# Splitting the weights into two parts on ScalarE and VectorE in halves, with a list of pieces of its own for each engine

## The edit

- GpSimd no longer splits MLP weights, nor the second and third QKV matrix. ScalarE now casts the upper part and VectorE subtracts for the lower part, each in two halves of a matrix (24 pieces `("ws", r, i, half)`), and a `qs` of those two QKV matrices likewise. The first QKV matrix is still cast by VectorE and subtracted by GpSimd.
- `ORDER` (TensorE), `VECTOR_ORDER`, `SCALAR_ORDER` and `POOL_ORDER` are now four literal lists. On TensorE the second block's patches `("c", 1)` stand behind `x`, `k`, `q`, `vt` of block 0, not ahead of them; mixing `W`, values `v`, projections and hidden pieces stand in other places throughout.
- At the start, the first QKV matrix is loaded ahead of the second half of x; positions, constants and bias rows are loaded in parts (`pos0`, `pos1`, `ident`, `const`, `conv_b`, `brows`), and each engine waits for its part where it first needs it. ScalarE's and VectorE's split of the second block's patches is a piece `cs` of the lists, in its place on ScalarE behind `x` of block 0.
- `IDLE` has 85 useless matmuls where it had 80, in other places, and they write to other banks in `T` and `W`.

```diff
-    o = [("qs", 0), ("c", 0), ("c", 1), ("x", 0, 0), ("x", 0, 1), ("k", 0, 0), ("q", 0, 0), ("vt", 0, 0)]
+ORDER = [
+    ("c", 0), ("x", 0, 0), ("k", 0, 0), ("q", 0, 0), ("vt", 0, 0), ("c", 1), ("S", 0, 0, 0), ("S", 0, 0, 1),
+    ("x", 0, 1), ("T", 0, 0, 0), ("v", 0, 0, 0), ("S", 0, 0, 2), ("k", 0, 1), ("W", 0, 0, 0), ("T", 0, 0, 1),
...
+    ("h", "V1", 1, 0), ("h", "V1", 1, 1), ("h", "V1", 1, 2), ("s", "F", 1), ("h", "V2", 1, 0), ("h", "V2", 1, 1),
+    ("h", "V2", 1, 2), ("s", "V1", 1), ("s", "V2", 1),
+]
+VECTOR_ORDER = [
+    ("qs", 0), ("c", 0), ("x", 0, 0), ("cs",), ("k", 0, 0), ("c", 1), ("x", 0, 1), ("W", 0, 0, 0), ("W", 0, 0, 1),
...
+SCALAR_ORDER = [
+    ("x", 0, 0), ("cs",), ("k", 0, 0), ("q", 0, 0), ("vt", 0, 0), ("E", 0, 0, 0), ("x", 0, 1), ("E", 0, 0, 1),
...
+POOL_ORDER = [
+    ("qs", 0), ("k", 0, 0), ("vt", 0, 0), ("c", 1), ("k", 0, 1), ("p", 0, 0), ("k", 1, 0), ("nh", "a", 0),
...
 IDLE = {
-    ("gate", 0): 2, ("cb", 0): 2, ("cb", 1): 1, ("x", 1, 0): 3, ("x", 1, 1): 3, ("x", 5, 1): 3, ("k", 1, 0): 2,
...
+    ("k", 0, 0): 2, ("T", 0, 1, 0): 1, ("W", 0, 1, 1): 5, ("q", 1, 0): 1, ("vt", 1, 0): 1, ("O", 0, 1): 1,
...
+        def halved(w, half):
+            n = w.shape[1] // 2
+            return w[:, half * n:(half + 1) * n, :]
...
                 if i >= 2:
-                    sp.wait_ge(ws_hi, i - 1)
-                    sp.wait_ge(ws_lo, i - 1)
+                    sp.wait_ge(ws_hi, 2 * (i - 1))
+                    sp.wait_ge(ws_lo, 2 * (i - 1))
...
             for t in range(BTILES):
                 load(f"x{t}", xp_sb[:, 0, t, :, :], x[:, 0, t, :, :])
+            load("qkv0", qkv_sb[0][:], qkv0)
             load(f"x{BTILES}", xp_sb[:, 1, :, :, :], x[:, 1, :, :, :])
-            load("qkv0", qkv_sb[0][:], qkv0)
+            load("pos1", pos_sb[:, bt(1), :], pos[:, bt(1), :])
+            load("brows", brows_sb[:], brows.partition_broadcast(128))
...
             def transpose_probs(a, b, t):
                 n = pair_no(a, b, t)
-                if ("T", a, b, t) in IDLE:
-                    pe.wait_ge(shifted, n)
-                    idle(("T", a, b, t), R[:, (n + 1) % 2, :])
                 if n >= 1:
                     pe.wait_ge(pt_ready, n)
+                    idle(("T", a, b, t), R[:, 2, :])
...
+            def weight_upper(r, i, half):      # ScalarE
+                if half == 0:
+                    act.wait_ge(raw_loaded[i], 16 * (r + 1))
+                    wait_slot_free(act, r, i)
+                A(halved(w_parts[r % 2][i][0], half), halved(raw[i], half), ACT.Copy).then_inc(ws_hi, 1)
...
-            def weight_upper(r, i):            # VectorE
-                dve.wait_ge(raw_loaded[i], 16 * (r + 1))
-                wait_slot_free(dve, r, i)
-                v.tensor_copy(w_parts[r % 2][i][0], raw[i][:]).then_inc(ws_hi, 1)
+            def weight_lower(r, i, half):
+                dve.wait_ge(ws_hi, 2 * CAST_NO["ws", r, i] + half + 1)
+                hi, lo = [halved(p, half) for p in w_parts[r % 2][i]]
+                v.tensor_tensor(lo, halved(raw[i], half), hi.bitcast(F32), ALU.subtract).then_inc(ws_lo, 1)
...
-            def weight_lower(r, i):            # GpSimd
-                pool.wait_ge(ws_hi, SPLIT_NO["ws", r, i] + 1)
-                hi, lo = w_parts[r % 2][i]
-                g.tensor_tensor(lo, raw[i][:], hi.bitcast(F32), ALU.subtract).then_inc(ws_lo, 1)
```

More of the change, by code:

```diff
@@ L76 @@
 NORM_BEHIND = {("M", 0): "ln2", ("M", 1): "ln2", ("E3", 0): "b", ("E3", 1): "b", ("F", 0): "d", ("V2", 1): "d"}
[L79 to L98, removed]
@@ L157 @@
-ORDER = _order()
+ORDER = [
[30 rows of a table added]
+]
+VECTOR_ORDER = [
[29 rows of a table added]
+]
+SCALAR_ORDER = [
[27 rows of a table added]
+]
+POOL_ORDER = [
[5 rows of a table added]
+]
 SPLIT_X = [p[1:] for p in ORDER if p[0] == "x" and p[1] != X_OF[2]]
 BOTH_X = [x for x in SPLIT_X if x[0] in (1, 3, 5, 6)]
[L163 to L188, removed]
@@ L191, in _scalar_order @@
[L191 to L203, removed]
-IDLE = {
[5 rows of a table removed]
+SPLIT_A = [0, 1, 3]
+CAST_NO = {("ws", r, i): 2 * r + i for r in range(len(ROUNDS)) for i in range(2)}
+IDLE = {
[6 rows of a table added]
 }
@@ L246, in _numbered @@
     return {p: i for i, p in enumerate([p for p in ORDER if p[0] == kind])}
-HIDDEN_NO, SECOND_NO, SPLIT_NO, VALUES_NO = _numbered("h"), _numbered("s"), _numbered("ws"), _numbered("v")
+HIDDEN_NO, SECOND_NO, VALUES_NO = _numbered("h"), _numbered("s"), _numbered("v")
 NORMS = {"a": 2, "ln2": 1, "b": 1, "c": 2, "n2": 1, "d": 1}
@@ L254 @@
 _at = 0
-for _p in [p for p in ORDER if p[0] in ("n", "nh")]:
+for _p in [p for p in VECTOR_ORDER if p[0] in ("n", "nh")]:
     _at += BTILES
@@ L265 @@
 SECOND_BANKS["s", "V1", 1] = 0
-RESIDUAL_AT = {("c", 0): ("A0", 0), ("c", 1): ("A0", 1)}
+RESIDUAL_AT = {("vt", 0, 0): ("A0", 0), ("c", 1): ("A0", 1)}
 for _b in range(2):
@@ L274 @@
     RESIDUAL_AT[("n", "n2", _b)] = ("F", _b)
-RESIDUAL_NO = {RESIDUAL_AT[p]: i for i, p in enumerate([p for p in ORDER if p in RESIDUAL_AT])}
+RESIDUAL_NO = {RESIDUAL_AT[p]: i for i, p in enumerate([p for p in POOL_ORDER if p in RESIDUAL_AT])}
 def tower(nc, x, conv_w, pos, qkv0, proj0, inw, outw, mw1, mw2, ew1, ew2, eb2, gw, qkv2, proj2, qkv3, proj3,
@@ L304, in tower @@
         const_sb = sb("const_sb", [128, NCONST])
+        conv_b = sb("conv_b", [TILE, DIM])
         ident = const_sb[:, ID_AT:ID_AT + 128]
@@ L395, in row @@
             return brows_sb[0:parts, i * DIM:(i + 1) * DIM].unsqueeze(1).broadcast_to([parts, n, DIM])
-        LOADS = [f"x{t}" for t in range(BTILES + 1)] + ["conv_w0", "conv_w1", "pos", "brows", "const", "cols", "gcols", "qkv0", "qkv1", "qkv2", "qkv3", "proj0",
-                 "proj1", "proj2", "proj3", "hcols", "gw", "eb2"]
+        LOADS = [f"x{t}" for t in range(BTILES + 1)] + ["conv_w0", "conv_w1", "conv_b", "pos0", "pos1", "ident", "brows", "const", "cols", "gcols", "qkv0", "qkv1", "qkv2",
+                 "qkv3", "proj0", "proj1", "proj2", "proj3", "hcols", "gw", "eb2"]
         loaded = {n: sem("loaded_" + n) for n in LOADS}
@@ L558, in patches @@
             def patches(b):
+                claim(("c", b))
                 if b == 0:
@@ L582, in tokens_to_channels @@
                 src = {0: H, 1: NRM, 2: Y, 3: NRM, 4: H, 5: NRM, 6: NRM}[k]
+                if k == 0:
+                    pe.wait_ge(loaded["ident"], 16)
                 claim(turn)
                 if k == 0:
-                    pe.wait_ge(loaded["const"], 16)
                     wait_emptied(pe, ("c", b))
@@ L607, in project @@
                         pe.wait_ge(xs_lo, 2 * (SPLIT_X.index((X_OF[a], b)) + 1))
-                        pe.wait_ge(qs_hi, SPLIT_A.index(a) + 1)
-                        pe.wait_ge(qs_lo, SPLIT_A.index(a) + 1)
+                        pe.wait_ge(qs_hi, 2 * SPLIT_A.index(a) + 2)
+                        pe.wait_ge(qs_lo, 2 * SPLIT_A.index(a) + 2)
                 g = gbanks((n, a, b), HALF, BLOCK)
@@ L686, in mix @@
                 n = pair_no(a, b, t)
-                idle(("W", a, b, t), R[:, 0, :])
-                pe.wait_ge(pt_ready, n + 1)
-                if t % 2 == 0:
-                    wait_emptied(pe, ("v", a, b, t // 2))
                 if t == 0:
@@ L696, in mix @@
                     pe.wait_ge(o_ready, n)
+                idle(("W", a, b, t), R[:, 3, SLOT:])
+                pe.wait_ge(pt_ready, n + 1)
+                if t % 2 == 0:
+                    wait_emptied(pe, ("v", a, b, t // 2))
                 for s in range(2):
@@ L720, in hidden @@
                 if i == 0:
-                    pe.wait_ge(ws_hi, 2 * r + 1)
-                    pe.wait_ge(ws_lo, 2 * r + 1)
+                    pe.wait_ge(ws_hi, 4 * r + 2)
+                    pe.wait_ge(ws_lo, 4 * r + 2)
                     n = SPLIT_X.index(({"M": 2, "F": 6, "V1": 6, "V2": 6}.get(rnd, 3), b)) + 1
@@ L749, in second @@
                     idle(("s", rnd, b), R[:, first_bank, :])
-                pe.wait_ge(ws_hi, 2 * r + 2)
-                pe.wait_ge(ws_lo, 2 * r + 2)
+                pe.wait_ge(ws_hi, 4 * r + 4)
+                pe.wait_ge(ws_lo, 4 * r + 4)
                 h = HIDDEN_NO["h", rnd, b, HK // 2 - 1] + 1
@@ L898, in channels @@
                 whole, upper = XT[:, :, bc(b)], XH[:, :, bc(b)]
+                if (k, b) == (1, 0):
+                    act.wait_ge(loaded["gcols"], 16)
                 if k in GAINS and (k, b) not in BOTH_X:
@@ L965, in values_of @@
                 wait_full(act, turn)
+                if (a, b, j) == (0, 0, 0):
+                    wait_emptied(act, ("c", 1))
+                    act.wait_ge(loaded["const"], 16)
+                    act.wait_ge(loaded["brows"], 16)
                 src = gslots(turn, GK, 4).rearrange("p i (g c) -> p i g c", g=GROUPS)
@@ L1006, in gelu, with qkv_upper @@
                     A(dst, tmp, ACT.Copy).then_inc(hid_hi, 1)
+            def qkv_upper(a, half):
+                if half == 0:
+                    act.wait_ge(loaded[f"qkv{a}"], 16)
```

(89 more changed lines are left out.)

## What the kernel has to compute

```python
h = tok(x)                      # 16x16 patches @ conv_w + conv_b + pos_emb
h = ln(h + attn0(h))            # weights (1 + A + A*A/2) / sum, no exp
# L0 ffn
x = ln1(h)-attention (softmax, 12 heads), residual
x = x + gelu(x @ mlp_w1 + b1) @ mlp_w2 + b2             # 192 -> 768 -> 192
xm = ln2(x); logits = xm @ gate_w.T + gate_b; gates = softmax(top2(logits))
x = x + sum_e comb[e] * (gelu(xm @ exp_w1[e] + exp_b1[e]) @ exp_w2[e] + exp_b2[e])   # 4 experts, dense
h = ln(h + x)
h = ln(h + single_head_attention(h))                    # softmax over 36 keys, scale 1/sqrt(192)
# L1 ffn: attention and MLP; the second half of the images sums three branches
# (channels kept: 192, 96, 64) weighted by gumbel_weights
h = ln(h + ffn1(h))
```

## The kernel as it stood

| what | value |
|---|---|
| time, median of 3 runs | 341.99 us (341.43 to 342.8) |
| profiled execution: own time, span | 342.03 us, 340.2 us |
| busy: TensorE (matmul) | 302.6 us, 89% |
| busy: VectorE | 203.5 us, 60% |
| busy: ScalarE | 150.5 us, 44% |
| busy: GpSimd | 106.3 us, 31% |
| chain that ended last | PE 61%, DVE 18%, ACT 8%, issue 7%, DMA 3%, POOL 3% |
| TensorE busy in 0-20, 20-40, 40-60, 60-80 us | 15.86, 16.92, 17.98, 17.32 us |
| TensorE busy in 80-160 us (four stretches of 20) | 18.35, 18.75, 17.91, 18.45 us |
| TensorE busy in 160-240 us | 18.58, 20.00, 19.47, 18.87 us |
| TensorE busy in 240-320 us | 17.21, 18.06, 17.32, 18.02 us |
| TensorE busy in 320-341 us | 13.50 us |
| granted clock below 1.00 | 160-180: 0.83; 240-260: 0.64; 260-280: 0.94; 300-320: 0.91; 320-341: 0.84 |

### Profiler output for the unedited kernel

The page is one execution under the profiler, slowest core; times in us unless marked ns, Lnnn a source line. Parts: engine busy times, 40 slices in busy tenths (PEclk is TensorE's granted clock), DMA queues, the critical chain, the costliest instruction groups (busy, mean ns, idle before and its releaser), DMA issues.

```text
span 340.2 us, 6650 instructions
## 1 busy us (share of the span) xinstructions
PE 302.6 (89%) x2696; PEld 267.6 (79%) x2696; DVE 203.5 (60%) x448; ACT 150.5 (44%) x304; POOL 106.3 (31%) x72
## 2 busy tenths in 40 slices
PE   8688899897899988989899999998699897979992
PEld 6685768676688888979799998887568676869991
DVE  2552546787654568398444547466634769363884
ACT  2236636546485354174234534513423455704530
POOL 0081273414522233036842424321601403040011
PEclk9999999999999999999699999999955999997996
DMA  7950020120204002022211200110000000000001
GB/s 239 377 181 0 2 94 4 27 108 0 94 2 139 2 2 93 2 70 94 69 34 61 71 2 26 28 35 20 0 0 2 1 2 2 1 2 0 2 12 42
DMA packets 6558, 16.53 MB, mean 49 GB/s; under 512 B 1116, under 2 KB 3616, under 8 KB 6528
## 3 DMA queue, kind: packets, MB, share of 16 engines
q1 hardware_dynamic: 5584, 14.13, 12.9%
q10 hardware_dynamic: 944, 1.97, 1.8%
HBM read 15.22 MB, written 0.88 MB: 47 GB/s over the span
## 4 chain that ended last, share of the span: by engine, by line
PE 61%; DVE 18%; ACT 8%; issue 7%; DMA 3%; POOL 3%; SPq 0%; POOLq 0%; DVEq 0%; ACTq 0%
PE G L636 6%; PE R L663 5%; PE R L545 5%; PE R L547 5%; PE R L546 5%; DVE keys L1187 5%; PE R L699 3%; DMA keys<-in_x 3%; PE G L552 3%; ACT hid_tmp L994 3%; DVE NRM L1121 3%; PE G L534 3%; PE G L647 2%; PE G L556 2%; PE G L553 2%
## 5 line engine op out<-in xcount | busy, mean ns | idle before, releaser
L994 ACT ACTIVATE hid_tmp<-G,hcols_sb 128x288 f32<-128x288 f32 x84 | 37.2, 495 | 65.4 <-PE G L556 57.7
L1467 POOL TENSOR_TENSOR w_parts<-raw_w,w_parts 128x1536 fp32r<-128x1536 f32 (+1 forms) x12 | 38.2, 3181 | 62.8 <-DVE w_parts L1241 62.8
L545 PE MATMUL R<-w_parts,hid_hi 128*96 128x192 f32 x216 | 55.3, 256 | 0.8 <-DVE hid_lo L1235 0.7
L547 PE MATMUL R<-w_parts,hid_lo 128*96 128x192 f32 x216 | 55.0, 255 | 0.0
L546 PE MATMUL R<-w_parts,hid_hi 128*96 128x192 f32 x216 | 55.0, 255 | 0.0
L1235 DVE TENSOR_TENSOR hid_lo<-hid_tmp,hid_hi 128x576 fp32r<-128x576 f32 x33 | 34.4, 1048 | 23.9 <-ACT hid_hi L1006 23.6
L1461 POOL TENSOR_TENSOR rs<-shifted_var,mhalf 96x3 f32<-96x3 f32 (+3 forms) x13 | 12.7, 977 | 92.1 <-DVE shifted_var L1101 92.1
L545 PEld LDWEIGHTS R<-w_parts,hid_hi 128*96 128x96 f32 x216 | 35.6, 165 | 1.1 <-issue 1.1
L546 PEld LDWEIGHTS R<-w_parts,hid_hi 128*96 128x96 f32 x216 | 35.6, 165 | 0.0
L547 PEld LDWEIGHTS R<-w_parts,hid_lo 128*96 128x96 f32 x216 | 35.5, 164 | 0.0
L663 PE MATMUL R<-keys,QT 96*36 96x216 f32 x192 | 25.0, 378 | 4.3 <-POOL keys L1452 2.8
(11 more groups left out here) (179 smaller groups left out, 731.4 us busy)
## 6 DMA issues: line engine op xcount, KB each, us to landing
raw_w<-in_ew SPq DMA_DIRECT2D x4, 768.0 KB, 4.9
raw_w<-in_ew SPq DMA_DIRECT2D x4, 576.0 KB, 3.9
keys<-in_x SPq DMA_DIRECT2D x3, 288.0 KB, 5.8
keys<-in_x SPq DMA_DIRECT2D x1, 864.0 KB, 10.8
raw_w<-in_mw SPq DMA_DIRECT2D x1, 768.0 KB, 15.0
raw_w<-in_fw SPq DMA_DIRECT2D x1, 768.0 KB, 4.5
brows_sb<-in_brows ACTq DMA_DIRECT2D x1, 675.5 KB, 12.1
values<-in_conv_w ACTq DMA_DIRECT2D x2, 288.0 KB, 4.7
```

Source lines behind the costliest of these rows:

```text
L545: mm(o, w[0], m[0], start=start, stop=False)
L547: return mm(o, w[1], m[0], start=False, stop=stop)
L994: out_of(turn, A(tmp[:, u, :], gbanks(turn, 128, BLOCK)[:, u, :], ACT.Gelu, bias=hcols_sb[:, bias, 2 * i + u:2 * i + u + 1]))
L1467: g.tensor_tensor(lo, raw[i][:], hi.bitcast(F32), ALU.subtract).then_inc(ws_lo, 1)
```

## Forecast, written ahead of the run

TensorE was taken to bound the kernel, busy 302.6 of 340.2 us. From 342 us: less 2 (MLP), 4 (start), 3 (lists), plus 1 (useless matmuls), less 1 (clock), giving 333 us, range 325 to 341.

## Measured

Run time went down by 5.9%.

The changed kernel takes 320.87 us (319.98 to 323.43, 4 runs) against 341.71 us before: a ratio of 0.9409, 95% interval 0.9339 to 0.9478.

What follows compares the result with a forecast made beforehand.

Steps and rivals of the forecast that it cites:

- the MLP stages: MLP stages: TensorE waits only 1 to 2 us in 20 there, so 2 us were counted as gain.
- the start: Kernel start: block 0's transposes no longer wait behind second-block patches, which fill waits for projections and spread keys; 4 us gained.
- finer lists in the attentions: 20 to 100 and 240 to 341 us: finer interleaving of attention recovers 3 us of some 20 us idle.
- useless matmuls: TensorE: five more useless matmuls cost 1 us, set against the gain from the lists.
- the clock: TensorE's granted clock: may give 1 us back, of some 17 us lost in five stretches.
- GpSimd's stretching of VectorE's work: VectorE's 33 hidden-value subtractions: average 1.048 us against 0.66 us elsewhere, so about 13 us of VectorE's time is stretching.
- The strongest way to the other side: Literal lists make an engine wait for another's late piece, the clock falls in a second stretch: 345 us; slower given 0.09.

## Afterwards

### Why the prediction was wrong

The prediction said 333 us and 325 to 341, by 2 us for the MLP stages, 4 us for the start, 3 us for finer lists in the attentions less 1 us for useless matmuls, and 1 us of clock. The direction was right, the size was not: 320.9 us. Two terms were sized far too low: the MLP and expert stage (2 us, measured 10.5) and the clock (1 us, measured some 6, of which 3.4 lie in that same stage).

**The main cause** is the new lists, and in them the split, whose place in the order decides what it is worth; the clock followed. Moving the split to ScalarE and VectorE with the old lists made the kernel slower, 351.3 us. The new lists with GpSimd still subtracting took 325 to 337 us, both together 320.9 us. Counted as span times granted clock, which is steadier from run to run: 323.8 us before, 325.7 with the split alone, 315.2 with the lists alone, 309.2 with both. So the new lists (with the start) bring 8.6 us, the split 6.0 us on top of them and nothing without them. A part of the 6.0 is that in the kernel with the lists alone GpSimd's subtractions stood ahead of a layer norm's inverse deviation; another part is that VectorE's own work slowed beside them (three normalisations 6.63 us instead of 0.95, for which TensorE waited 3.3 us). On top of these 14.6 us comes the clock: 15.3 us of it were lost before by the median of all runs, 16.7 in the profiled one, and 9.6 after. The places of the halves matter: with the halves of the first two attentions back to back at their old places the changed kernel took 327.4 us by the shorter two of four runs (ratio to the kernel before 0.9600 instead of 0.9409). Which other parts of the lists bring what, beyond the start, was not taken apart.

**The MLP and expert stage, forecast at 2 us, gave 10.5.** This is the step that failed most. It reasoned from TensorE's idle time, "1 to 2 us in 20", and took only a part of it. The stretch of 120.4 us had 6.5 us of idle, after it 1.7 of 109.9 us, so 4.9 us went there. The other 5.6 us are busy time and had no place in the sum: 3.4 us of clock, lost after one wait, and 2.3 us of useless matmuls (8.76 us of them in this stage before, 6.49 after). Eight of these (the 16 records below) stood ahead of one piece and are gone from there, others were added. They are on the chain of the kernel before, whose later rows show TensorE held by VectorE's add `RB`; columns: start us, us, what:

```profile
134.72 1.81 PE R L534 x16
...
161.07 1.95 issue
163.02 0.75 DVE RB L1401
163.82 0.79 PE G L534 x2
```

The timeline there, before:

```profile
159.84 2.65 POOL L1467 TENSOR_TENSOR w_parts<-raw_w,w_parts 128x1152 fp32r<-128x1152 f32 x1 [3.01 <-DVE w_parts L1241]
161.04 2.06 DVE L1235 TENSOR_TENSOR hid_lo<-hid_tmp,hid_hi 128x576 fp32r<-128x576 f32 x1 [1.28 <-ACT hid_hi L1006]
...
163.82 0.79 PE L534 MATMUL G<-const_sb 128*128 128x128 f32 x2 [1.42 <-DVE RB L1401]
```

GpSimd's subtraction ends at 162.49, VectorE's at 163.10, 0.61 us later, which is a little less than its own length (0.74 to 0.76 us where GpSimd is idle); behind it the add of the expert biases runs late, TensorE waits 1.42 us, and the windows show what that costs:

```profile
160.00:164.00 4.00, 2.58 (x17) 2.08 (x16) 2.73 (x2) 2.44 (x5) 3.72 (x6) 0.94 0.27 67
164.00:168.00 4.00, 4.00 (x13) 3.12 (x14) 1.51 (x2) 0.10 (x1) 3.71 (x8) 0.50 0.35 129
168.00:172.00 4.00, 4.00 (x33) 4.00 (x32) 0.79 (x2) 1.58 (x3) 1.62 (x4) 0.70 0.00 0
```

The clock is at half (1.2 GHz) from 164 to 168 us, though TensorE is busy there without a gap. Over the 20 us from 160 it was 0.83: 3.4 us lost, more than the wait. With the split alone moved, in the old lists, for all matrices or only from the experts on, this stage took 116.2 us and the clock in it stayed at 1.00, so 4.2 us of the 10.5 are shown to be the split's; the other 6.2 came only with the new lists and were not taken apart further. The Trainium skill, "SBUF — State Buffer", section "SBUF: two separate sides", says that a VectorE operation with two SBUF inputs and a GpSimd operation that reads SBUF take turns on a shared port pair, and the one that comes second waits for the whole of the first. The trace agrees: another such subtraction took 3.11 us on the chain, from 146.96 to 150.07, beside a GpSimd subtraction that ended at 149.44.

**GpSimd's stretching of VectorE's work, put at 13 us of VectorE's time, was 9.5.** The forecast took 0.66 us as the length of a hidden-value subtraction with GpSimd idle. That is its share of the chain; in the timeline it takes 0.74 to 0.76 us, and all 33 had a mean of 760 ns after the change. The new split has a price of the same kind, which the forecast did not name: beside VectorE's new halves GpSimd's `rs` took 2.83 us, at 210.25 us and on the chain, where it takes 0.87 us elsewhere.

**The start, forecast at 4 us, was sized about right.** The first projection's add came 2.4 us earlier. With the old order of the start in the changed kernel it took 325.7 us, 4.8 us more. Two waits of TensorE are back then, 3.5 and 2.7 us. First scores came only 1.1 us earlier (26.59 against 27.72 us), though the transposes began 5.9 us earlier (13.60 against 19.51): the second block's patches now stand between the two, and TensorE waited 1.88 us for the load of the constants and 1.34 us for a split, up to 16.12 us, and ran below full clock behind these waits:

```profile
15.00:20.00 5.00, 3.88 (x18) 3.91 (x19) 3.14 (x6) 3.08 (x6) 0.09 (x1) 0.66 1.04 337
```

That fall, 1.7 us, was not in the forecast; before, the clock was 1.00 there.

**The attentions, forecast at 3 us less 1 for useless matmuls.** The forecast spoke of some 20 us idle between 20 and 100 us and from 240 to 341 us; its own table of busy time gives 25.5. The last attention's first block alone gave 5.6 us, of which 4.2 are clock (0.81 of 25.1 us, then 0.97 of 19.6). Before, TensorE waited 2.8 us for GpSimd's part of the spread keys (4.32 us on the chain, up to 243.5 us, in the stage ahead), and then ran at a clock of 0.50 from 248 to 260 us: 8.6 us of clock were lost between 244 and 264 us, three times the wait. The stage ahead grew by 1.3 us, as the fall that is left lies in it. The term for useless matmuls missed that there are five more in all, but fewer in the MLP and expert stage, where they take 2.3 us less. What the 85 cost or hold up now was not tried. At the end 3.4 us were gained, some 1.9 of them clock (0.89 of 41.3 us before, 0.93 of 37.9 after); why the clock was higher there stays open.

**The clock, forecast at 1 us, gave some 6** (5.7 by the medians of all runs, 7.1 by the two profiled ones; 3.9 if the longer runs of the kernel before are left out). The forecast had added up 17 us of lost clock and then left it standing, as if waits and clock were two accounts. They hang together: both falls of the kernel before that were followed up (at 164 and at 244 us) came right behind a wait, of 1.4 and 2.8 us, and in the MLP and expert stage the fall was gone once the wait was. But not every wait has a fall behind it: before, TensorE waited 2.63 us up to 14.64 us, and the clock stayed at 1.00 until 160 us. One deep fall is left after the change (0.83 over the single head's second block, 4.4 us lost), where TensorE has several short waits, none over 1.1 us. The Trainium skill, "TensorE: Matmul & The Clock Gate", section "HAM oscillation — how this bites in real kernels", tells of kernels that lose clock in this way, wait after wait; this trace agrees in that half clock (0.50) stood behind the waits of 1.4 and 2.8 us.

**The strongest way to the other side** was named as lists that make one engine wait for another, so that the clock falls in a second stretch, at 345 us. Something like it happened to the split in the old lists (351.3 us, 23.9 us of lost clock), not in the new ones.

### What to carry to other kernels

An engine change and an order of work are to be judged together: the same move of work made the kernel 3.6% slower in the old lists and was worth about 6 us at full clock in lists written for it. Put added pieces of an in-order engine in halves, each where nobody downstream waits for that engine, and look for a long-latency helper (here the inverse deviation on GpSimd) that would stand behind them. When a wait of TensorE ahead of a stretch at half clock goes away, count the clock as part of what the wait cost, some two to three times its own length here (3.4 us for 1.4; 8.6 us between 244 and 264 us for 2.8).

### What was not expected of the hardware

- GpSimd's work as 128x192 operations stretched VectorE's subtraction of hidden values only from 760 to 825 ns, and as whole matrices (128x1536 or 1152) to 992 ns. Three normalisations of 0.95 us took 1.72 us beside the first and 6.63 us beside the second. GpSimd paid in turn: 13 of the short ones took 10.96 us, 0.84 us each, where 14 took 8.11 us (0.58 us each) in another stretch.
- The same kernel ran at a mean granted clock of 0.935 to 0.983 from one execution to the next (new lists with GpSimd: 324.95 to 337.37 us) while span times clock moved by 4.1 us, and fell as the clock fell.
